# Window attention on one core: scores from 32-channel row groups in two pairs, unnormalised probabilities, row sums on TensorE

## The chip, the cores and the metric

The kernel runs on one core of one Trainium2 chip. The metric is the device time of one execution in microseconds (us). Three executions of the kernel before took 4200.9, 4207.64 and 4209.31 us; their median is 4207.64 us.

## The reference, cut to what matters

One block of a network on an image batch x of shape (8, 128, 56, 56). Its first half is window attention, its second a spectral token mixer (causal convolution with 16 filters by Fourier transforms). The change touches only the attention.

```python
# per image: 49 windows of 64 tokens (7 x 7 windows of 8 x 8), 128 channels = 8 heads of 16
proj = xw @ W_qkv + b_qkv                      # xw: the normalised image, by windows
q_win, k_win = q.mean over tokens, k.mean over tokens
r_idx = top_k(q_win * SCALE @ k_win.T, 4)      # the 4 windows whose keys each window reads
k_sel, v_sel = k[r_idx], v[r_idx]              # 256 tokens for each window
attn = softmax(q_h * SCALE @ k_sel.T, axis=-1) # per window and head: 64 x 256
o = attn @ v_sel                               # per window and head: 64 x 16
out = (o + lepe) @ W_o + b_o                   # lepe: 3 x 3 depthwise convolution of v
```

## The kernel before, in words

Everything is fp32. The function `attention_and_dft` works through the eight images in one hardware loop (the last image stands behind it), and `filter_and_product` and `inverse_and_store` follow. An image has these stages, each engine with its own instruction stream and semaphores between them:

1. Queries and keys for seven rows of windows: two matmuls of 448 columns for each row (L456, L457). ScalarE writes `qT` (L585), VectorE writes `kT` (L709) and sums both over the tokens (L711, L714); then the routing logits, the best four (L718 to L724), and a DMA of the indices out and back (`route`).
2. Values, by channels (L468, evicted by ScalarE into `vpad`) and by tokens (L471, evicted by VectorE in two instructions a row into `vtok`, L729).
3. Attention over 49 windows, a hardware loop over rows of seven with the seven unrolled.
4. Output projection and residual (L443, L444, L702), norm, Fourier transform along the tokens and its store.

Heads are taken in four pairs `hp`; a pair has 128 score rows (two heads by 64 queries) and 256 key columns, one PSUM bank (`ps[:, hp]`, banks 0 to 3). GpSimd gathers the keys of the four routed windows and makes `qz`, a copy of the queries for each head in which all other channels are zero (L318, L321), so that one matmul over all 128 channels gives the scores of one pair. SyncE gathers the values by DMA (L272). For window w the chain is: scores (`scores`, L390) -> row maximum, negated (`maxima`, L650) -> exponential with its row sum (`exps`, L555) -> reciprocal and multiplication on VectorE for three pairs and on GpSimd for the fourth (L669, L674, L328) -> transposes on TensorE, two pairs (a = 0 or 1) into bank 4 + a (`transposes`, L404) -> copy to `probT` by ScalarE (L574 for a = 0, L578 for a = 1) -> values (`values`, L421), where pair `hp` writes 32 partitions of bank 6 or 7 for 128 columns -> even heads masked by ScalarE (L563), odd heads added by VectorE into `oT` (L681). VectorE also does one or two of the nine taps of the depthwise convolution in each window (`positional`, L660, L663).

The order is written out by hand. In the step of window w TensorE issues: all four score matmuls of w+1, transposes a=0 of w, values a=0 of w-1, transposes a=1 of w, values a=1 of w-1. ScalarE issues: exponentials of pairs 0 and 1 of w+1, copy a=0 of w, exponentials of pairs 2 and 3 of w+1, copy a=1 of w, even heads of w-1. Each transpose group waits until its bank has been copied out for the window before. An fp32 matmul has two records in the trace, a transpose has one.

Of the kernel before, what the change touches and what calls it, by code (L numbers as in the profile page):

```python
# [53 lines left out]
BUF = [0, 1, 0, 1, 0, 1, 2]  # L54


def constants():
# [7 lines left out]
    c["head_parity"] = np.stack([(np.arange(C) // HD) % 2 == h for h in range(2)]  # L65
                                + [np.arange(C) // HD == h for h in range(HEADS)], 1).astype(np.float32)
# [75 lines left out]
def attention_and_dft(nc, x_d, wqkv_d, bqkv_d, lepe_w_d, lepe_b_d, wo_d, bo_d, cst, x2_d, spec_d, route_d):  # L142

    with ExitStack() as ctx:
# [3 lines left out]
        def sem(name):  # L148
# [11 lines left out]
        qT = sb("qT", [C, T])  # L160
        kT = sb("kT", [C, T])
        vpad = sb("vpad", [C, HW + 2, HW + 2])
        vtok = sb("vtok", [WT, NWIN, C])
        oT = sb("oT", [C, T])
        utok = sb("utok", [NA, RF, C])
# [3 lines left out]
        bqs = sb("bqs", [C, 1])  # L169
# [4 lines left out]
        hpar = sb("hpar", [C, 2 + HEADS])  # L174
# [7 lines left out]
        ksel = sb("ksel", [C, NW, TOPK * WT])  # L182
        vsel = sb("vsel", [C, NW, 2, C])
        qz = sb("qz", [C, NW, HEADS, WT])
        nmax = sb("nmax", [C, 3, NHP])
        rsum = sb("rsum", [C, 3, NHP])
        rinv = sb("rinv", [C, 3, NHP])
        prob = sb("prob", [C, 3, NHP, TOPK * WT])
        probT = sb("probT", [C, 3, 2, 2, 2, C])
        oeven = sb("oeven", [C, 3, WT])  # L190
        ustage = sb("ustage", [NFA, 2, 4, 512])
# [9 lines left out]
        gathered, s_ready, max_done, exp_done, t_ready, t_evac0, t_evac1, norm_last = map(  # L201
            sem, ("gathered", "s_ready", "max_done", "exp_done", "t_ready", "t_evac0", "t_evac1", "norm_last"))
        pv_done, rinv_done, norm_done, even_done, o_evac, lepe_done = map(
            sem, ("pv_done", "rinv_done", "norm_done", "even_done", "o_evac", "lepe_done"))
# [4 lines left out]
        v_gathered = [sem(f"v_gathered{u}") for u in range(NW)]  # L209
# [16 lines left out]
        def outputs(i):  # L226
            return ps[:, 6 + i % 2, 0:C]
# [12 lines left out]
        with nc.Block() as block:  # L240
            @block.sync
            def _(sp):
                for s in (x2_stored, route_stored, *u_stored):
                    sp.sem_inc(s, 16 * FREE)
                def load_image(b):
# [13 lines left out]
                    (qspread[:].rearrange("p a b -> p (a b)"), cst["quarter_spread"]), (ident[:], cst["ident"]), (mean_mat[:], cst["mean_mat"]), (hpar[:], cst["head_parity"]),  # L259
                    (dft[:].rearrange("p a b -> p (a b)"), cst["dft"]),  # L260
# [3 lines left out]
                assert len(loads) == 15  # L264


                def gather_values(b, w, i):

                    routed = load_route(w, mybir.EngineType.SP)
                    sp.wait_ge(pv_done, NWIN * b + w + 1)  # L270
                    for j, n in enumerate(routed):
                        sp.dma_start(vsel[(j % 2) * WT:(j % 2 + 1) * WT, i, j // 2, :],  # L272
                                     vtok[:, bass.ds(n, 1), :].rearrange("p a c -> p (a c)")).then_inc(v_gathered[i], 16)

                def whole_image(b, final):
# [6 lines left out]
                    sp.wait_ge(vt_done, 14 * b + 14)  # L282
                    alone(sp)
                    with sp.Fori(0, NW) as g:
                        for i in range(NW):
                            gather_values(b, g * NW + i, i)
# [19 lines left out]
            def _(pool):  # L306
                nc.gpsimd.memset(vpad[:], 0.0).then_inc(ready0, 1)
                nc.gpsimd.memset(epsc[:, 0:1], EPS_C).then_inc(ready0, 1)
                nc.gpsimd.memset(epsc[:, 1:2], EPS_T).then_inc(ready0, 1)
                pool.wait_ge(consts_loaded, 16 * 15)  # L310

                def gather(b, w, i):

                    u = i
                    gw = NWIN * b + w
# [15 lines left out]
                def whole_image(b):  # L331
# [4 lines left out]
                    for i in range(NW):  # L336
                        if i >= 5:
                            normalise_last(b, i - 5, i - 5)
                        gather(b, i, i)
# [11 lines left out]
            def _(pe):  # L351
# [56 lines left out]
                def values(b, g, i, a):  # L408
# [14 lines left out]
                    if a == 1:  # L423
                        last.then_inc(pv_done, 1)
# [1041 lines left out]
```

## Time and profile before

| | us |
|---|---|
| median of three runs | 4207.64 (4200.9 to 4209.31) |
| the profiled execution | 4190.71 |
| its span, first to last instruction | 4188.9 |
| TensorE busy | 3849.7 (92%) |
| VectorE busy | 2939.2 (70%) |
| ScalarE busy | 2153.5 (51%) |
| GpSimd busy | 1323.3 (32%) |

The span is what the trace covers; the run's own time is 1.8 us more. PE is TensorE's matmul row, PEld its weight loads, DVE VectorE, ACT ScalarE, POOL GpSimd, SPq the DMA issues of SyncE. Starts are in us from the start of the span. A record of a matmul ends when its result is in PSUM, so records overlap where matmuls are pipelined; the distance from start to start tells the rate.

### The profile page before, as it was taken

How to read it: one execution, taken by the hardware profiler on the slowest of the kernel's cores; microseconds unless marked ns; L12 is line 12 of the kernel's file. 1: busy time of each engine (PE TensorE's matmuls, PEld its weight loads, DVE VectorE, ACT ScalarE, POOL GpSimd, SP SyncE). 2: the span in 40 equal slices, each digit the busy share in tenths (PEclk: the TensorE clock that was granted, in tenths of full speed). 3: DMA queues.
4: the chain of work that ended last, by engine and by line, in shares of the span. 5: the costliest groups of instructions: out<-in, count | busy, mean ns of one | idle time of the engine just before them, and what ended most of it. 6: DMA issues, size and time to landing. Idle time of an engine off the chain costs nothing. (4 is left out here: it accounts for less than half of the span.)

```text
span 4188.9 us, 128001 instructions
## 1 busy us (share of the span) xinstructions
PE 3849.7 (92%) x44378; PEld 2756.1 (66%) x44378; DVE 2939.2 (70%) x6662; ACT 2153.5 (51%) x5925; POOL 1323.3 (32%) x2666
## 2 busy tenths in 40 slices
PE   8999999999999999999999997589999999995799
PEld 5765765765765765775775773078888888883455
DVE  6986986986985985995995994956666666662122
ACT  4754763763763773772772772545555555551000
POOL 3732742741741751750660660101111111110000
PEclk9999999999999999999999998979999999997899
DMA  1111111101101101101111114312222222213553
GB/s 34 35 31 58 35 31 57 36 19 69 36 20 67 37 22 65 37 23 63 38 25 62 36 26 88 68 39 60 60 60 60 60 61 63 63 55 128 175 171 129
DMA packets 263878, 241.38 MB, mean 58 GB/s; under 512 B 38345, under 2 KB 247573, under 8 KB 254075
## 3 DMA queue, kind: packets, MB, share of 16 engines
q1 hardware_dynamic: 262283, 222.37, 18.6%
q10 hardware_dynamic: 1152, 12.85, 0.7%
q8 instruction: 310, 5.08, 0.5%
q14 instruction: 133, 1.09, 0.1%
HBM read 105.63 MB, written 78.08 MB: 44 GB/s over the span
## 5 line engine op out<-in xcount | busy, mean ns | idle before, releaser
L555 ACT ACTIVATE prob<-ps,nmax 128x256 f32<-128x256 f32 x1568 | 729.8, 471 | 297.6 <-DVE nmax L650 296.6
L390 PE MATMUL ps<-ksel,qz 128*128 128x256 f32 x3136 | 779.9, 392 | 12.9 <-DVE vtok L729 12.9
L1302 DVE COPY gf<-psb 128x512 f32<-128x512 f32 x800 | 515.5, 686 | 323.1 <-PE psb L1134 315.1
L1241 ACT ACTIVATE gf<-psb 128x512 f32<-128x512 f32 x800 | 435.2, 595 | 445.9 <-PE psb L1134 445.5
L318 POOL TENSOR_TENSOR qz<-qT,hpar 128x512 f32<-128x512 f32 x392 | 410.6, 1048 | 799.8 <-DMA route<-route_scratch 716.6
L390 PEld LDWEIGHTS ps<-ksel,qz 128*128 128x128 f32 x3136 | 561.5, 189 | 152.9 <-ACT prob L555 65.2
L650 DVE TENSOR_REDUCE nmax<-ps 128x1 f32<-128x256 f32 x1568 | 612.1, 416 | 44.6 <-PE ps L390 20.5
L674 DVE TENSOR_SCALAR prob<-prob,rinv 128x256 f32<-128x256 f32 x1176 | 524.3, 474 | 27.9
L421 PE MATMUL ps<-probT,vsel 128*32 128x128 f32 x6272 | 494.9, 279 | 39.6 <-DVE oT L681 28.1
L321 POOL COPY ksel<-kT 128x64 f32 x1568 | 528.4, 381 | 0.0
L404 PE MATMUL ps<-ident,prob 128*128 128x128 f32 x3136 | 492.7, 280 | 22.6 <-DVE prob L674 16.8
L1134 PEld LDWEIGHTS psb<-vcur,ms 114*128 114x128 bf16 x12800 | 400.7, 98 | 103.3 <-issue 101.3
L404 PEld LDWEIGHTS ps<-ident,prob 128*128 128x128 f32 x3136 | 359.1, 141 | 147.0 <-issue 68.1
L1134 PE MATMUL psb<-vcur,ms 114*128 114x64 bf16 x12800 | 444.8, 193 | 5.2 <-issue 4.4
L1142 PE MATMUL psb<-gf,ux 128*32 128x128 f32 x12672 | 431.2, 276 | 7.2 <-issue 7.1
L328 POOL TENSOR_TENSOR prob<-prob,rinv 128x256 f32<-128x256 f32 x392 | 252.6, 644 | 544.5 <-DVE rinv L669 544.5
L421 PEld LDWEIGHTS ps<-probT,vsel 128*32 128x32 f32 x6272 | 287.1, 109 | 173.4 <-issue 134.2
L1407 PE MATMUL psc<-idft,yin 114*128 114x392 f32 (+1 forms) x896 | 308.7, 507 | 74.9 <-DMA idft<-const_idft_dram 53.2
L663 DVE SCALAR_TENSOR_TENSOR xn<-vpad,lw,xn (+1 forms) x448 | 345.3, 771 | 12.6 <-DVE xn L660 0.2
L1142 PEld LDWEIGHTS psb<-gf,ux 128*32 128x32 f32 x12672 | 322.6, 109 | 34.0 <-issue 10.4
L1407 PEld LDWEIGHTS psc<-idft,yin 114*128 114x128 f32 (+1 forms) x896 | 174.7, 196 | 209.2 <-issue 52.2
L555 ACT ACTIVATION_READ_ACCUMULATOR prob<-ps,nmax 128x1 f32 x1568 | 310.2, 198 | 0.0
(123 smaller groups left out, 4319.0 us busy)
## 6 DMA issues: line engine op xcount, KB each, us to landing
vsel<-vtok SPq DMA_DIRECT2D x1568, 32.0 KB, 1.8
spectrum_scratch<-ustage SPq DMA_DIRECT2D x32, 792.0 KB
xin<-spectrum_scratch SPq DMA_DIRECT2D x49, 512.0 KB, 5.1
product_scratch<-zst SPq DMA_DIRECT2D x49, 512.0 KB, 3.6
yin<-product_scratch SPq DMA_DIRECT2D x48, 456.0 KB
xs<-in_x_dram SPq DMA_DIRECT2D x8, 1568.0 KB, 6.4
x_scratch<-xs SPq DMA_DIRECT2D x8, 1568.0 KB, 5.2
x<-x_scratch SPq DMA_DIRECT2D x8, 1568.0 KB, 21.7
```

The lines of the kernel that those rows point to most:

```text
L321: last = nc.gpsimd.tensor_copy(ksel[:, u, j * WT:(j + 1) * WT], kT[:, bass.ds(n * WT, WT)])
L390: nc.tensor.matmul(ps[:, hp, 0:TOPK * WT], qz[:, u, 2 * hp:2 * hp + 2, :], ksel[:, u, :], start=True, stop=True).then_inc(s_ready, 1)
L404: last = nc.tensor.transpose(ps[:, 4 + a, (2 * h + kt) * C:(2 * h + kt + 1) * C], prob[:, u, 2 * a + h, kt * C:(kt + 1) * C], ident[:])
L421: last = nc.tensor.matmul(outputs(i)[32 * hp:32 * hp + 32, :], vsel[:, i, kt, 32 * hp:32 * hp + 32], probT[:, BUF[i], a, h, kt, :], start= ...
L555: nc.scalar.activation(prob[:, u, hp, :], ps[:, hp, 0:TOPK * WT], ACT.Exp, bias=nmax[:, u, hp:hp + 1], accum_out=rsum[:, u, hp:hp + 1]).th ...
L650: nc.vector.tensor_reduce(nmax[:, u, hp:hp + 1], ps[:, hp, 0:TOPK * WT], AX.X, ALU.max, negate=True).then_inc(max_done, 1)
L674: nc.vector.tensor_scalar(prob[:, u, hp, :], prob[:, u, hp, :], rinv[:, u, hp:hp + 1], None, ALU.mult).then_inc(norm_done, 1)
L1134: last = nc.tensor.matmul(ps[:, 2 + blk % 4, 64 * e:64 * e + 64], ms[:, odd, 8 * blk + e, :], vcur[:, z, odd, :], start=True, stop=True)
L1142: last = nc.tensor.matmul(ps[32 * g:32 * g + 32, 6 + f, i * C:(i + 1) * C], turned(z, f, jl, 2 * odd + c), gf[:, odd, f * 2 * JL + 2 * jl ...
L1241: nc.scalar.activation(dst, src, ACT.Copy).then_inc(g_evac1, 1)
L1302: nc.vector.tensor_copy(dst, src).then_inc(g_evac0, 1)
L1407: last = nc.tensor.matmul(ps[:, r, 0:NI], yin[0:n, z, t, r * C:(r + 1) * C], idft[0:n, r, t, :], start=(t == 0), stop=(t == NFT - 1))
```

## The change

- **Scores.** `qz` now holds, for each window, the queries twice (`qz[:, w, 0]` with the odd heads zeroed, `qz[:, w, 1]` with the even ones), written by ScalarE at the projection by two ACTIVATEs with a scale per channel; the GpSimd copy is gone. Pair `hp` takes only its own 32 channels: 32 rows of the array, 128 columns, 256 keys.
- **Order.** The scores of pairs 0 and 1 and those of pairs 2 and 3 are issued apart, with transposes between.
- **Softmax.** The row sums of `exps`, the reciprocal of them and the multiplications (L669, L674, L328) are gone. The maximum is one VectorE instruction for two banks.
- **Values.** `vtok` and `vsel` hold the value channels twice, with odd and with even heads zeroed. 16 matmuls of 64 columns give the values and 16 more with a mask of ones (`spar`) the row sums, spread over the same partitions; `hp` is the innermost loop. VectorE takes the reciprocal of 64 columns and multiplies (`inverse_sum`, `normalise`); the even and odd head instructions are gone.
- **Loops and buffers.** The 49 windows are unrolled inside the loop over images. Keys and values have 4 buffers instead of 7, `prob` and `probT` 2 instead of 3. `qz` and `prob` share memory with `utok` and `ustage` of the Fourier stage. `vtok` is cleared once by GpSimd at the start.

```diff
 # TensorE
+                def scores(b, w, a):
+                    gw = NWIN * b + w
+                    if a == 0:
+                        pe.wait_ge(gathered, gw + 1)
+                    pe.wait_ge(exp_done, 4 * gw + 2 * a + 2)
+                    for hp in range(2 * a, 2 * a + 2):
+                        rows = slice(32 * hp, 32 * hp + 32)
+                        nc.tensor.matmul(ps[:, hp, 0:TOPK * WT], qz[rows, w].rearrange("p s t -> p (s t)"), ksel[rows, w % NBUF, :],
                                          start=True, stop=True).then_inc(s_ready, 1)
+                def transposes(b, w, a):
+                    gw = NWIN * b + w
+                    pe.wait_ge(exp_done, 4 * gw + 2 * a + 2 + 4)
                     if a == 0:
                         pe.wait_ge(t_evac0, gw + FREE)
                     else:
                         pe.wait_ge(t_evac1, gw + FREE)
...
+                def values(b, w):
+                    gw, u = NWIN * b + w, w % NBUF
+                    pe.wait_ge(v_gathered[u], 16 * (gathers(u) * b + TOPK * (w // NBUF + 1)))
+                    pe.wait_ge(o_evac, gw + 1)
+                    pe.wait_ge(t_evac0, gw + 1 + FREE)
+                    pe.wait_ge(t_evac1, gw + 1 + FREE)
+                    for total in range(2):
                         for kt in range(2):
+                            for eo in range(2):
+                                for hp in range(NHP):
+                                    rows = slice(32 * hp, 32 * hp + 32)
+                                    last = nc.tensor.matmul(ps[rows, 6 + w % 2, total * WT:(total + 1) * WT],
+                                                            spar[:, eo, :] if total else vsel[:, u, kt, eo, rows],
+                                                            probT[:, w % 2, hp, kt, eo * WT:(eo + 1) * WT],
+                                                            start=(kt == 0 and eo == 0), stop=(kt == 1 and eo == 1))
+                    last.then_inc(pv_done, 1)
...
+                    for k in range(NWIN + 2):
+                        for a in range(2):
+                            if k < NWIN:
+                                scores(b, k, a)
+                            if 0 <= k - 1 < NWIN:
+                                transposes(b, k - 1, a)
+                        if k >= 2:
+                            values(b, k - 2)
 # ScalarE
+                def exps(b, w, a):
                     gw = NWIN * b + w
+                    for hp in range(2 * a, 2 * a + 2):
+                        if hp % 2 == 0:
+                            act.wait_ge(max_done, 2 * gw + hp // 2 + 1)
+                        nc.scalar.activation(prob[:, w % 2, hp, :], ps[:, hp, 0:TOPK * WT], ACT.Exp,
+                                             bias=nmax[:, w % 2, hp:hp + 1]).then_inc(exp_done, 1)
+
+                def transposed(b, w, a):
+                    gw = NWIN * b + w
+                    if w >= 2 and a == 0:
+                        act.wait_ge(pv_done, gw - 1)
+                    act.wait_ge(t_ready, 2 * gw + a + 1)
+                    nc.scalar.activation(probT[:, w % 2, 2 * a:2 * a + 2].rearrange("p a b c -> p (a b c)"), ps[:, 4 + a, :],
+                                         ACT.Copy).then_inc(t_evac1 if a else t_evac0, 1)
...
+                        for eo in range(2):
+                            nc.scalar.activation(qz[:, k * NW:(k + 1) * NW, eo, :], ps[:, 2 * (k % 2), 0:ROW].rearrange("p (w t) -> p w t", w=NW),
+                                                 ACT.Identity, bias=bqs[:, eo:eo + 1], scale=qscale[:, eo:eo + 1]).then_inc(q_done, 1)
...
+                    for k in range(NWIN + 2):
+                        for a in range(2):
+                            if k >= 2:
+                                transposed(b, k - 2, a)
+                            if k < NWIN:
+                                exps(b, k, a)
 # VectorE
+                def maxima(b, w):
+                    gw = NWIN * b + w
+                    for a in range(2):
+                        dve.wait_ge(s_ready, 4 * gw + 2 * a + 2)
+                        nc.vector.tensor_reduce(nmax[:, w % 2, 2 * a:2 * a + 2], ps[:, 2 * a:2 * a + 2, 0:TOPK * WT], AX.X, ALU.max,
                                                 negate=True).then_inc(max_done, 1)
+                def inverse_sum(b, w):
+                    dve.wait_ge(pv_done, NWIN * b + w + 1)
+                    nc.vector.reciprocal(rinv[:, w % 2, :], ps[:, 6 + w % 2, WT:2 * WT]).then_inc(rinv_done, 1)
+                def normalise(b, w):
+                    dve.wait_ge(rinv_done, NWIN * b + w + 1)
+                    nc.vector.tensor_tensor(oT[:, w * WT:(w + 1) * WT], ps[:, 6 + w % 2, 0:WT], rinv[:, w % 2, :], ALU.mult).then_inc(o_evac, 1)
...
+                        nc.vector.tensor_reduce(qsum[:, k * NW:(k + 1) * NW], qz[:, k * NW:(k + 1) * NW].rearrange("p w s t -> p w (s t)"),
                                                 AX.X, ALU.add).then_inc(sums_done, 1)
...
+                            for eo in range(2):
+                                nc.vector.tensor_tensor(heads_of(vtok[:, k * NW + odd:k * NW + odd + 2 * n - 1:2, eo, :], eo),
...
+                    for k in range(NWIN + 3):
+                        if k < NWIN:
+                            maxima(b, k)
+                        if k >= 3:
+                            inverse_sum(b, k - 3)
+                        if k < NWIN:
+                            positional(b, k // NW, ([0, 1], [2], [3], [4], [5], [6], [7, 8])[k % NW])
+                        if k >= 3:
+                            normalise(b, k - 3)
```

## Rows read from the trace of the kernel before

**Rows 1.** The page: busy time by engine.

```profile
PE 3849.7 (92%) x44378; PEld 2756.1 (66%) x44378; DVE 2939.2 (70%) x6662; ACT 2153.5 (51%) x5925; POOL 1323.3 (32%) x2666
```

**Rows 2.** Three stretches: length; busy PE, PEld, DVE, ACT, POOL; PEclk; DMA, GB/s.

```profile
2730.00:2765.00 35.00, 35.00 (x366) 35.00 (x366) 17.20 (x23) 11.24 (x21) 0.00 (x0) 0.50 0.00 1
391.00:601.00 210.00, 200.77 (x1568) 150.91 (x1568) 198.17 (x553) 160.59 (x540) 136.54 (x269) 1.00 0.13 31
...
366.00:368.00 2.00, 2.00 (x6) 0.87 (x5) 2.00 (x5) 0.64 (x2) 0.00 (x0) 1.00 0.00 0
```

**Rows 3.** Timeline of one window step (start, length, engine, line, operation).

```profile
465.91 1.99 PE L390 MATMUL ps<-ksel,qz 128*128 128x256 f32 x8
...
467.74 0.60 PE L404 MATMUL ps<-ident,prob 128*128 128x128 f32 x4
...
468.27 0.64 PE L421 MATMUL ps<-probT,vsel 128*32 128x128 f32 x8
...
468.84 0.66 PE L404 MATMUL ps<-ident,prob 128*128 128x128 f32 x4
...
469.43 0.64 PE L421 MATMUL ps<-probT,vsel 128*32 128x128 f32 x8
...
469.99 1.99 PE L390 MATMUL ps<-ksel,qz 128*128 128x256 f32 x8
```

**Rows 4.** Timeline: first scores of that image, and its change to the projection.

```profile
391.86 2.51 PE L390 MATMUL ps<-ksel,qz 128*128 128x256 f32 x10 [1.63 <-DVE vtok L729]
...
599.43 0.60 ACT L578 ACTIVATE probT<-ps 128x512 f32<-128x512 f32 x1 [0.56 <-PE ps L404]
...
600.07 0.37 PEld L421 LDWEIGHTS ps<-probT,vsel 128*32 128x32 f32 x8 [0.36 <-ACT probT L578]
...
601.46 1.02 PE L443 MATMUL ps<-oT,wo 128*128 128x448 f32 x2 [0.74 <-DVE oT L681]
```

**Rows 5.** Groups by line: count, busy us, mean ns of one.

```profile
L555 ACT ACTIVATE prob<-ps,nmax 128x256 f32<-128x256 f32 x1568 | 729.8, 471 | 297.6 <-DVE nmax L650 296.6
L650 DVE TENSOR_REDUCE nmax<-ps 128x1 f32<-128x256 f32 x1568 | 612.1, 416 | 44.6 <-PE ps L390 20.5
L669 DVE RECIPROCAL rinv<-rsum 128x2 f32<-128x2 f32 x784 | 120.9, 154 | 0.2
L644 DVE RECIPROCAL rstd<-std 4x112 f32<-4x112 f32 x112 | 93.4, 834 | 26.9 <-ACT std L548 26.9
L681 DVE SCALAR_TENSOR_TENSOR oT<-ps,hpar,oeven 128x64 f32 (+1 forms) x392 | 107.3, 274 | 7.1 <-ACT oeven L563 7.1
L663 DVE SCALAR_TENSOR_TENSOR xn<-vpad,lw,xn (+1 forms) x448 | 345.3, 771 | 12.6 <-DVE xn L660 0.2
```

**Rows 6.** Timeline of the projection of queries and keys, then of values (VectorE, ScalarE).

```profile
362.78 1.16 ACT L585 ACTIVATE qT<-ps,bqs 128x448 f32<-128x448 f32 x2 [3.08 <-PE ps L456]
...
364.51 0.67 DVE L709 TENSOR_SCALAR kT<-ps,bk 128x448 f32<-128x448 f32 x1
365.10 0.61 DVE L711 TENSOR_REDUCE qsum<-qT 128x7 f32<-128x448 f32 x1
...
366.15 0.68 DVE L709 TENSOR_SCALAR kT<-ps,bk 128x448 f32<-128x448 f32 x1
...
388.28 1.27 DVE L729 TENSOR_TENSOR vtok<-ps,bvrow 64x512 f32<-64x512 f32 x2 [0.71 <-PE ps L471]
```

**Rows 7.** Timeline of TensorE in the second function: four column groups in turn.

```profile
3001.36 1.08 PE L1142 MATMUL psb<-gf,ux 128*32 128x128 f32 x32
3002.37 0.20 PE L1134 MATMUL psb<-vcur,ms 114*128 114x64 bf16 x1
```

**Rows 8.** Weight loads of L915 (two row groups in turn), ns min/median/max.

```profile
L915 PEld LDWEIGHTS psb<-lagw,lagr x14: 312/312/312, 2734.8 to 2735.9; 32*114 32x114 f32 x14
```

**Rows 9.** Timeline of the start.

```profile
0.78 2.90 POOL L307 MEMSET vpad<- 128x3364 f32 x1 [0.29 <-POOLq L1454]
...
11.38 1.83 PE L365 MATMUL ps<-xs,mean_mat 128*128 128x448 f32 x2 [11.38 <-ACT bqs L530]
```

More of the change, by code:

```diff
@@ L53 @@
 FREE = 1
-BUF = [0, 1, 0, 1, 0, 1, 2]
+NBUF = 4
 def constants():
@@ L64, in constants @@
     c["quarter_spread"] = np.repeat(np.eye(4, dtype=np.float32), C, axis=1)
-    c["head_parity"] = np.stack([(np.arange(C) // HD) % 2 == h for h in range(2)]
-                                + [np.arange(C) // HD == h for h in range(HEADS)], 1).astype(np.float32)
+    c["head_parity"] = np.stack([(np.arange(C) // HD) % 2 == h for h in range(2)], 1).astype(np.float32)
+    c["sum_parity"] = np.broadcast_to(np.stack([(np.arange(32) // HD) % 2 == h for h in range(2)]).astype(np.float32)[None],
+                                      (C, 2, 32)).reshape(C, 64).copy()
     n, f = np.arange(NA), np.arange(NFA)
@@ L173, in attention_and_dft @@
         mean_mat = sb("mean_mat", [C, C])
[L174 removed]
+        hpar = sb("hpar", [C, 2])
+        spar = sb("spar", [C, 2, 32])
         dft = sb("dft", [NA, 2, NFA])
@@ L208, in attention_and_dft @@
         passed = sem("passed")
-        v_gathered = [sem(f"v_gathered{u}") for u in range(NW)]
+        v_gathered = [sem(f"v_gathered{u}") for u in range(NBUF)]
         u_stored = [sem("u_stored0"), sem("u_stored1")]
@@ L224, in by_image, with heads_of, gathers @@
             return v.rearrange("p (n y x) -> p y n x", y=WS, n=NW)
-        def outputs(i):
-            return ps[:, 6 + i % 2, 0:C]
+        def heads_of(v, eo):
+            return v.rearrange("p w (h e c) -> p w h e c", h=NHP, e=2)[:, :, :, eo, :]
+        def gathers(u):
+            return TOPK * len(range(u, NWIN, NBUF))
         NGROUP, LAG = 16, 4
@@ L281, in whole_image @@
                     alone(sp)
-                    sp.wait_ge(vt_done, 14 * b + 14)
+                    sp.wait_ge(vt_done, 28 * b + 28)
                     alone(sp)
-                    with sp.Fori(0, NW) as g:
-                        for i in range(NW):
-                            gather_values(b, g * NW + i, i)
+                    for w in range(NWIN):
+                        gather_values(b, w)
                     sp.wait_ge(x2_ready, 7 * b + 7)
@@ L404, in transposes @@
                             last = nc.tensor.transpose(ps[:, 4 + a, (2 * h + kt) * C:(2 * h + kt + 1) * C],
[L405 removed]
+                                                       prob[:, w % 2, 2 * a + h, kt * C:(kt + 1) * C], ident[:])
                     last.then_inc(t_ready, 1)
[L408 to L424 removed]
@@ L426, in window_row @@
-                def window_row(b, g, first, final):
-                    for i in range(NW):
-                        w = g * NW + i
-                        more = not (final and i == NW - 1)
-                        before = not (first and i == 0)
-                        pg, pi = (g, i - 1) if i else (g - 1, NW - 1)
-                        if more:
-                            scores(b, w + 1, (i + 1) % NW, (0, 1, 2, 3))
-                        for a in range(2):
-                            transposes(b, w, i, a)
-                            if before:
-                                values(b, pg, pi, a)
+                def values(b, w):
[5 more added lines that the diff above has]
+                    for total in range(2):
+                        for kt in range(2):
+                            for eo in range(2):
[6 more added lines that the diff above has]
+                    last.then_inc(pv_done, 1)
```

227 lines of the change are left out of this document (55 added, 172 removed).

## The prediction

> **What bounds the kernel now.** I read the page first: TensorE is busy 92% of the span, VectorE 70%, ScalarE 51% [rows 1]. Then the attention stretch of one image by windows of time: of 210 us TensorE is busy 200.77, and the granted clock is 1.00, its upper level of 2.4 GHz [rows 2]. Then one step of one window in the timeline [rows 3]. Score matmuls start at 465.91 and again at 469.99, so a step takes 4.08 us. TensorE fills it alone: scores 1.83 (465.91 to 467.74), transposes a=0 0.53, values a=0 0.57, transposes a=1 0.59, values a=1 0.56; sum 4.08. No wait in it is longer than a change of shape costs (about 0.09 to 0.1 beyond the pace of the columns). From the first scores of an image to its projection it is 601.46 - 391.86 = 209.6 us [rows 4], 49 x 4.28: the 0.20 over 4.08 comes from fill, drain and the windows with two taps, in which VectorE is late. So TensorE's order and amount of work are the bound, and I have to ask of the change two things: how much TensorE work is left, and whether its new order still lets it run without a wait.
>
> **TensorE's work after.** From rows 3 I take 0.109 us for a pass of 128 columns, 0.216 for one of 256, 0.10 for a first load that nothing hides, and 0.163 from the last column to the result (eight score passes end at 1.99, the columns at 1.83).
> - Scores of two pairs. They lie in two row groups. If these run side by side, the columns take 0.107 + 2 x 0.216 = 0.54 us, with 0.02 between the two and 0.09 for the change of shape 0.65. If not, 0.107 + 4 x 0.216 + 0.09 = 1.06. The only row groups of the trace are L915's: two in turn, 366 records in 35.00 us, 0.096 each, at half the clock [rows 2, 8]. One load of 114 columns in 0.096 at half the clock would be faster than the 0.10 to 0.11 that 128 take here at the full clock; 0.193 for each, two at a time, fits. I take side by side.
> - Transposes, as before: 0.59 to the next shape, twice.
> - Values and sums: 32 matmuls, 64 records of 64 columns, four column groups in turn. L1142 does the like: 32 records of 128 columns, the same 4096 columns, start at 3001.36, and the next shape at 3002.37, 1.01 us [rows 7]. With 32 more starts I take 1.03. Upper end: its records start 1.01 / 32 = 0.03 apart at most; if the record and not the column were the limit, 64 x 0.0273 + 0.14 = 1.89.
>
> TensorE's sum is 2 x 0.65 + 2 x 0.59 + 1.03 = 3.51 us, 0.57 less than 4.08. On work alone the change wins.
>
> **The order after.** In step k TensorE issues scores(k, 0), transposes(k-1, 0), scores(k, 1), transposes(k-1, 1), values(k-2). Transposes(k-1, 1) write bank 5, and wait until ScalarE has copied out transposes(k-2, 1). ScalarE's order in step k is: copy(k-2, 0), the two exponentials of (k, 0), copy(k-2, 1), the exponentials of (k, 1). So copy(k-2, 1), whose data were there a step ago, stands behind exponentials that need the scores of this very step. Behind the waiting transposes stand values(k-2) and the scores of k+1, in TensorE's own order. That closes a circle within one step:
> - scores(k, 0) to their result: 0.107 + 2 x 0.216 + 0.163 + 0.02 = 0.72, and 0.04 to hand over (ScalarE's copy ends at 600.03, the load starts at 600.07 [rows 4]): 0.76. Ends: 0.70, and 1.19 if the row groups take turns.
> - maximum over two banks, 512 columns: 0.416 for 256 and 0.61 for 448 give 1.0 ns a column [rows 5, 6]; 0.68, hand-over 0.04: 0.72.
> - two exponentials to the start of the copy: one lasts 0.471, and two ACTIVATEs of 448 columns (0.63 each) last 1.16, so the next starts 0.10 before the end; 2 x 0.37 = 0.74. The accumulator read is gone. Ends: 0.70 and 0.94 (no overlap).
> - copy: 0.60, hand-over 0.04: 0.64 [rows 4].
> - transposes(k-1, 1) to the start of the values: 0.59.
> - values to the start of scores(k+1, 0): 1.03.
>
> Sum: 0.76 + 0.72 + 0.74 + 0.64 + 0.59 + 1.03 = 4.48 us a step. Nothing of it overlaps; TensorE stands about 1.0 us ahead of transposes(k-1, 1). With all short ends it is 4.33.
>
> **What lies beside it.** VectorE: two maxima 1.36, reciprocal of 64 columns 0.54 (0.154 for 2, 0.834 for 112, so 6.2 ns a column), one tap 0.77, product 0.27: 2.9, or 3.7 with two taps [rows 5]. With two taps it ends 0.7 us into the next step, before the scores at 0.76: the windows that now cost extra become free. ScalarE: 4 x 0.37 + 2 x 0.60 = 2.7. GpSimd loses the queries' copy and the fourth multiplication. The removed multiplications, even and odd heads are worth nothing here: none is in the circle. The gather by DMA has double the bytes and runs two or more steps ahead; GpSimd's key copies do too.
>
> **The sum per image.** The circle holds for steps 2 to 48, 47 x 4.48 = 210.6. Two steps of fill without a copy, each 0.76 + 0.72 + 0.94: 4.8. Drain, from the last copy a=1: 0.6 + 0.59 + two values 2.06 + result and hand-overs 0.3 + reciprocal 0.54 + product 0.3: 4.4. Together 219.8 against 209.6: +10.2.
> Ahead of the attention VectorE has no gap in the projection (kT, qsum, ksum from 364.51 to 366.15, 1.64 a row [rows 6]). The sum over queries now reads 896 columns for 448: +0.45, seven times +3.2. The value eviction takes four instructions for two, with half the columns each: TensorE paces it (a gap of 0.71 before each), and only the last row's 0.4 shows. So +3.6. The second ACTIVATE for the queries (0.53) has room within 2.1 us, and the Fourier store that its fifth row waits for (some 8 us after the first at 362.78) moves no more bytes at 366 to 368 [rows 2, 6].
> At the start GpSimd clears `vtok`, 12544 columns; 3364 take 2.90 [rows 9], so 10.8 us, and everything waits: the first matmul moves from 11.38 to about 15.6, +4.
> Total: 8 x (10.2 + 3.6) + 4 = +114 us on the profiled execution's 4190.71 (span 4188.9), 4305. The runs' median is 16.9 above that execution; so 4207.6 + 114 = 4322.
>
> **Rivals.**
> A. *The work counts, not the order* (the other side). If ScalarE's copy of a=1 were done before the transposes are due, the step would be TensorE's 3.51, 0.97 less: 47 x 8 x 0.97 = 365 off, 3957. For it: the copy's input is ready a step early. Against: ScalarE executes in order, and the exponentials stand ahead of it. In between, the kernel gets faster once the circle is under 4.48 - 114 / 376 = 4.18 us, which is 0.15 under all my short ends. 0.08 for both.
> B. *Row groups take turns.* Circle +0.43, 376 x 0.43 = +162: 4484. For it: L915 doesn't show long moves of two groups at once. 0.10. The Trainium skill (TensorE: Matmul & The Clock Gate, Measured speedup vs the span model) gives 3.07 times for four row tiles with 512 columns, so it speaks against B; no run here shows that figure.
> C. *The value records are limited one by one*: 1.89 for 1.03, +323: 4645. For it: nothing in the trace of four groups starts faster than 0.0273 on average [rows 7]. Against: L1142's pace is just that of its columns, and so doesn't tell. 0.10. The same page (Wait — 56ns, not 53.3ns?) says that starts of small matmuls never come closer than about 25 ns; by that rule 64 starts would be an estimated 1.6 us, and the kernel slower still than my forecast.
> D. *The clock falls.* L915's short 32-row matmuls kept TensorE busy for all of 35 us, and the granted clock was 0.50, 1.2 GHz; in attention before it was 1.00 [rows 2]. If the step with its 1 us of waiting and half-used rows ran at the lower level, scores would cost 0.55, transposes 0.5 and values 0.95 more: +2.0, 376 x 2.0: 5070. Against: in attention longer moves and all four column groups are at work. 0.07.
>
> **Numbers.** Forecast 4322, chance 0.65, its own range 4250 to 4420 (the step 4.33 to 4.7). Range with B and C: 4235 to 4660. A measurement of this kernel tells about 0.2% (8 us) from no change. Faster 0.09 (A, and the lower tail), within 0.2% 0.02, slower 0.89.
>
> **What would show it.** In the timeline after: a step of about 4.5 us in all windows, two taps or not; TensorE idle some 1 us ahead of the transposes a=1, released by ScalarE's copy of a=1, which starts right behind two exponentials; ScalarE waiting for the maximum of pairs 0 and 1; records of two pairs' scores 0.02 apart, 0.216 between passes; values of about 0.9 us; qsum about 1.06 long; the first matmul at 15 to 16. The forecast is wrong if copies of a=1 run before the exponentials, if the step is near 3.5 or if the granted clock in attention is under 1.00.

## The result, and the profile after

The kernel is slower: 4408.51 us, median of four runs (4405.03 to 4413.33), against 4204.48 for the kernel before beside it; ratio 1.0485, 95% interval 1.0467 to 1.0503. The profiled execution took 4410.87 us with a span of 4409.0, so the span is 220.1 longer. The forecast was 4322 with +114. The time lies in the forecast's own range and 86 us above its point. The circle that it named is the bound. The span grew 106 us more than forecast. Some 66 of them are the granted clock, which the forecast took as full throughout the attention, 30 are a mis-sized link of the circle, and 10 the rest.

The page of the kernel after (as in [rows 1, 5]; the second line is the granted TensorE clock in 40 slices, in tenths; for groups: count, busy us, mean ns, idle before and what ended it; `shared` is `prob`, L534 the exponentials, L617 the maximum, L391 the transposes, L542 the copies to `probT`):

```profile
PE 3707.7 (84%) x63194; PEld 2535.1 (57%) x63194; DVE 2438.9 (55%) x4422; ACT 1911.2 (43%) x4024; POOL 476.1 (11%) x1882
...
PEclk8998999999898999899899899788999999997899
...
L534 ACT ACTIVATE shared<-ps,nmax 128x256 f32<-128x256 f32 x1568 | 656.2, 470 | 832.2 <-DVE nmax L617 831.3
L617 DVE TENSOR_REDUCE nmax<-ps 128x2 f32<-128x512 f32 x784 | 541.5, 692 | 786.2 <-PE ps L379 786.2
L391 PE MATMUL ps<-ident,shared 128*128 128x128 f32 x3136 | 525.4, 293 | 381.2 <-ACT probT L542 380.4
...
L542 ACT ACTIVATE probT<-ps 128x512 f32<-128x512 f32 x784 | 466.2, 597 | 7.8 <-PE ps L391 7.8
```

All four engines are less busy than before, and the span is longer. In the attention no engine is busy throughout: in the third window below TensorE, the busiest, has 153.80 of 200 us. ScalarE waits 831.3 us for VectorE's maximum, VectorE 786.2 for the scores, TensorE 380.4 for ScalarE's copy ahead of the transposes. Three engines that wait for each other are a circle. Here is one turn, the timeline of the kernel after:

```profile
125.60 0.70 PE L379 MATMUL ps<-ksel,shared 32*128 32x256 f32 x4
...
126.23 0.66 PE L391 MATMUL ps<-ident,shared 128*128 128x128 f32 x4
126.37 0.69 DVE L617 TENSOR_REDUCE nmax<-ps 128x2 f32<-128x512 f32 x1 [1.55 <-PE ps L379]
...
126.82 0.70 PE L379 MATMUL ps<-ksel,shared 32*128 32x256 f32 x4
127.10 0.84 ACT L534 ACTIVATE shared<-ps,nmax 128x256 f32<-128x256 f32 x2 [2.02 <-DVE nmax L617]
...
127.83 0.60 ACT L542 ACTIVATE probT<-ps 128x512 f32<-128x512 f32 x1
...
128.54 0.42 PEld L391 LDWEIGHTS ps<-ident,shared 128*128 128x128 f32 x4 [1.42 <-ACT shared L534]
128.57 0.63 PE L391 MATMUL ps<-ident,shared 128*128 128x128 f32 x4 [1.05 <-ACT probT L542]
...
129.12 0.49 PEld L406 LDWEIGHTS ps<-probT,vsel 128*32 128x32 f32 x32 [0.17 <-issue]
...
129.60 0.63 PE L406 MATMUL ps<-probT,spar 128*32 128x64 f32 x32
130.16 0.30 PEld L379 LDWEIGHTS ps<-ksel,shared 32*128 32x128 f32 x4
```

Read it by starts. Scores of pairs 0 and 1 at 125.60; maximum 126.37 (0.77); exponentials 127.10 (0.73); copy a=1 127.83 (0.73), ending 128.43; the transposes' load 128.54 (0.11 to hand over); values 129.12 (0.58); next scores 130.16 (1.04). Sum 4.56 us, against 4.08 in [rows 3]. The matmul records before 128.57 end 1.05 earlier: that is TensorE's pause. The scores of pairs 2 and 3, at 126.82, don't matter: their maximum is only needed for exponentials behind the copy.

Four windows of time in the kernel after (columns as in [rows 2]) show the rest of the story, the granted clock:

```profile
205.00:235.00 30.00, 24.03 (x470) 16.86 (x472) 15.42 (x31) 15.04 (x36) 4.60 (x24) 0.83 0.22 53
235.00:255.00 20.00, 15.64 (x332) 10.22 (x328) 11.91 (x24) 10.75 (x26) 3.06 (x16) 1.00 0.24 58
...
450.00:650.00 200.00, 153.80 (x3516) 104.14 (x3516) 116.64 (x232) 111.90 (x264) 31.47 (x164) 1.00 0.25 61
...
436.00:440.00 4.00, 3.93 (x15) 2.21 (x15) 1.79 (x3) 2.04 (x5) 1.22 (x4) 0.50 0.41 98
```

Most of attention runs at 1.00 (2.4 GHz), but the first windows of each image run at 0.50 (1.2 GHz), and in five of eight images there are dips further on (first row), where steps take 5.1 to 5.8 us, three even 6.37, instead of 4.56. Over the attention of all eight images the granted clock is 0.95 on average; in the kernel before it is 1.00 there.

**The account of the 220 us**, from starts in both timelines (first matmul; first queries-and-keys matmul, first scores and first projection matmul of each image):

| stretch | before | after | change | forecast |
|---|---|---|---|---|
| start, to the first matmul | 11.4 | 16.5 | +5.1 | +4 |
| queries and keys to first scores, 8 images | 250.4 | 286.6 | +36.2 | +29 |
| first scores to projection, 8 images | 1674.1 | 1855.8 | +181.6 | +82 |
| all else | | | -2.8 | 0 |

### The profile page after: what moved, and what is told of

It reads as the page before. It is cut to its first block and busy times, and to the rows that moved or that the text cites. A ratio compares the mean times of both kernels' runs of the same rounds, so it can differ in the third digit from the quotient of the medians.

```text
span 4409.0 us, 152574 instructions
## 1 busy us (share of the span) xinstructions
PE 3707.7 (84%) x63194; PEld 2535.1 (57%) x63194; DVE 2438.9 (55%) x4422; ACT 1911.2 (43%) x4024; POOL 476.1 (11%) x1882
## 5 line engine op out<-in xcount | busy, mean ns | idle before, releaser
L534 ACT ACTIVATE shared<-ps,nmax 128x256 f32<-128x256 f32 x1568 | 656.2, 470 | 832.2 <-DVE nmax L617 831.3
L617 DVE TENSOR_REDUCE nmax<-ps 128x2 f32<-128x512 f32 x784 | 541.5, 692 | 786.2 <-PE ps L379 786.2
L391 PE MATMUL ps<-ident,shared 128*128 128x128 f32 x3136 | 525.4, 293 | 381.2 <-ACT probT L542 380.4
L391 PEld LDWEIGHTS ps<-ident,shared 128*128 128x128 f32 x3136 | 344.4, 146 | 671.5 <-ACT shared L534 540.2
L379 PE MATMUL ps<-ksel,shared 32*128 32x256 f32 x3136 | 577.2, 449 | 26.5 <-DVE vtok L670 14.0
L542 ACT ACTIVATE probT<-ps 128x512 f32<-128x512 f32 x784 | 466.2, 597 | 7.8 <-PE ps L391 7.8
L379 PEld LDWEIGHTS ps<-ksel,shared 32*128 32x128 f32 x3136 | 246.0, 193 | 138.2 <-issue 89.5
L630 DVE SCALAR_TENSOR_TENSOR xn<-vpad,lw,xn 128x448 f32<-128x448 f32 x448 | 276.1, 616 | 4.0
L406 PE MATMUL ps<-probT,vsel 128*32 128x64 f32 x12544 | 269.4, 229 | 0.3
L406 PE MATMUL ps<-probT,spar 128*32 128x64 f32 x12544 | 262.6, 227 | 0.7 <-issue 0.5
```

Of the source, the lines that this page charges most:

```text
L379: nc.tensor.matmul(ps[:, hp, 0:TOPK * WT], qz[rows, w].rearrange("p s t -> p (s t)"), ksel[rows, w % NBUF, :], start=True, stop=True).then ...
L391: last = nc.tensor.transpose(ps[:, 4 + a, (2 * h + kt) * C:(2 * h + kt + 1) * C], prob[:, w % 2, 2 * a + h, kt * C:(kt + 1) * C], ident[:])
L406: last = nc.tensor.matmul(ps[rows, 6 + w % 2, total * WT:(total + 1) * WT], spar[:, eo, :] if total else vsel[:, u, kt, eo, rows], probT[: ...
L534: nc.scalar.activation(prob[:, w % 2, hp, :], ps[:, hp, 0:TOPK * WT], ACT.Exp, bias=nmax[:, w % 2, hp:hp + 1]).then_inc(exp_done, 1)
L542: nc.scalar.activation(probT[:, w % 2, 2 * a:2 * a + 2].rearrange("p a b c -> p (a b c)"), ps[:, 4 + a, :], ACT.Copy).then_inc(t_evac1 if ...
L617: nc.vector.tensor_reduce(nmax[:, w % 2, 2 * a:2 * a + 2], ps[:, 2 * a:2 * a + 2, 0:TOPK * WT], AX.X, ALU.max, negate=True).then_inc(max_d ...
```

## The experiments

Ratios are to the kernel before, run beside each on the same chip. "Attention" is the third row of the table above, the sum over eight images; "step" is the distance of undisturbed score groups; "clock" is the granted clock from 450 to 650 us (from 450 to 600 where marked *), a stretch of one image, and "all images" its mean over the attention of all eight.

| kernel | us | ratio (95%) | step | attention | clock | all images |
|---|---|---|---|---|---|---|
| before | 4204.48 | 1 | 4.08 | 1674.1 | 1.00* | 1.00 |
| changed | 4408.51 | 1.0485 (1.0467 to 1.0503) | 4.56 | 1855.8 | 1.00 | 0.95 |
| `copies_first` | 4018.6 | 0.9562 (0.954 to 0.9584) | 3.53 | 1447.4 | 0.98* | 0.96 |
| `four_scores` | 4530.19 | 1.0775 (1.0747 to 1.0804) | 4.56 | 1978.4 | 0.90 | 0.87 |
| `both_orders` | 3924.38 | 0.9338 (0.9317 to 0.936) | 2.7 to 4.1 | 1356.0 | 0.97* | 0.97 |
| `no_sums` | 4725.17 | 1.1244 (1.1221 to 1.1267) | 5.52 | 2169.0 | 0.53 | 0.50 |
| `filler` | 4394.52 | 1.0461 (1.0444 to 1.0479) | 4.56 | 1833.6 | 1.00 | 0.97 |
| `no_sums_filler` | 4207.06, one run | | 4.11 | 1656.3 | 0.98 | 0.97 |
| `act_inside` | 4752.16, one run | | 4.70 | 2190.5 | 0.75 | 0.77 |
| `act_outside` | 4480.67, one run | | 4.56 | 1919.8 | 0.88 | 0.90 |
| `inside_filler` | 4455.45, one run | | 4.70 | 1885.4 | 1.00 | 0.97 |
| `outside_filler` | 4394.71, one run | | 4.56 | 1834.4 | 1.00 | 0.97 |
| `half_qsum` | 4383.36, one run | | 4.56 | 1859.2 | 0.95 | 0.94 |
| `orders_start` | 3941.73 | 0.9386 (0.9371 to 0.9402) | 2.7 to 4.2 | 1362.1 | 0.97* | 0.97 |

**1. ScalarE's order alone** (`copies_first`).

```diff
                     for k in range(NWIN + 2):
                         for a in range(2):
                             if k >= 2:
                                 transposed(b, k - 2, a)
+                        for a in range(2):
                             if k < NWIN:
                                 exps(b, k, a)
```

> Only ScalarE's order in a step changes: both copies of transposes(k-2) stand before all exponentials of k. Theory (a circle within one step, 4.56 us: scores of pairs 0 and 1, maximum, two exponentials, copy a=1, transposes a=1, values): the circle is opened, the copy a=1 is done before its transposes are due, and the step falls to TensorE's own work, 2 x 0.65 + 2 x 0.59 + 1.03 = 3.51 to 3.6 us; 376 x 0.96 less, some 25 given back by VectorE in windows with two taps: about 4050 (3990 to 4090), faster than the kernel before the change. Rival (the work added for sums and doubled values is what costs, the order is harmless): no change, 4408 within 10.

It took 4018.6 us, 390 less than the changed kernel, with the same instructions. The timeline of `copies_first`, and one step as a window (length, busy PE, PEld, DVE, ACT, POOL, clock):

```profile
119.95 1.09 ACT L542 ACTIVATE probT<-ps 128x512 f32<-128x512 f32 x2
...
119.97 0.70 PE L379 MATMUL ps<-ksel,shared 32*128 32x256 f32 x4
...
121.47 0.84 ACT L534 ACTIVATE shared<-ps,nmax 128x256 f32<-128x256 f32 x2 [0.43 <-DVE nmax L618]
...
121.89 0.66 PE L391 MATMUL ps<-ident,shared 128*128 128x128 f32 x4
...
123.51 0.70 PE L379 MATMUL ps<-ksel,shared 32*128 32x256 f32 x4
```

```profile
119.97:123.50 3.53, 3.51 (x87) 2.38 (x80) 2.48 (x6) 2.65 (x8) 0.77 (x4) 1.00 0.35 86
```

Both copies run while the scores are still being computed; the transposes at 121.89 wait for nothing, and TensorE is busy 3.51 of 3.53 us. That is rival A's step, and the 3.51 of the forecast's sum. The circle is shown by this: one move of one instruction takes 1.03 us out of every step.

**2. TensorE's order alone, then both** (`four_scores`, `both_orders`).

```diff
                         for a in range(2):
                             if k < NWIN:
                                 scores(b, k, a)
+                        for a in range(2):
                             if 0 <= k - 1 < NWIN:
                                 transposes(b, k - 1, a)
```

> Only TensorE's order changes: scores of all four pairs, then both transposes, then values. Four row groups run at once, so TensorE's work falls by some 0.6 us a step; ScalarE's order stays. Theory (the circle): none of it shows, the step stays 4.56 and the time at 4408 (4390 to 4440; more idle time may bring more stretches at the lower clock, up to 60 us more). Rival (TensorE's work sets the step): 376 x 0.6 less, about 4180.

The step stays 4.56 where the clock is full, as the circle says; the issue "in two pairs between transposes" neither makes nor breaks it. But it is 122 us slower than the changed kernel, more than I had allowed for. A row of its timeline and its window:

```profile
502.50 0.63 PE L391 MATMUL ps<-ident,shared 128*128 128x128 f32 x4 [1.63 <-ACT probT L543]
```

```profile
450.00:650.00 200.00, 134.61 (x3205) 97.12 (x3204) 103.88 (x214) 103.55 (x246) 31.28 (x164) 0.90 0.24 57
```

TensorE's pause in one piece, 1.63 us for 1.05, goes with a lower clock: 0.87 for 0.95 over all images. That the one piece is the reason isn't shown, since the order of TensorE's work changed with it.

> Both changes of order at once: copies before exponentials on ScalarE, four score matmuls together on TensorE. Theory: with the circle open the saved TensorE work counts: TensorE about 2.9 us a step, VectorE 2.9 and 3.7 with two taps, ScalarE 2.7; the chain scores, two maxima, exponentials of pairs 2 and 3, copy a=0, transposes a=0 gives about 3.1 to 3.2: 4408 - 376 x 1.3 = 3920 (3870 to 3970). Rival (row groups take turns, so four together save nothing): as with the copies alone, about 4050.

3924.38 us, 6.6% under the kernel before: this version beats both kernels. TensorE's waits in the timeline of `both_orders` are now of another kind:

```profile
507.50 0.65 PE L406 MATMUL ps<-probT,vsel 128*32 128x64 f32 x32 [1.17 <-DMA vsel<-vtok]
...
511.89 0.32 PE L406 MATMUL ps<-probT,vsel 128*32 128x64 f32 x8 [1.62 <-DMA vsel<-vtok]
```

The gather of the values by DMA, which I had cost at nothing for the changed kernel, and rightly, is what is late next.

**3. Less work on TensorE** (`no_sums`: the 16 matmuls of the row sums are left out, and VectorE inverts the values instead, so the output isn't the reference's).

```diff
-                    for total in range(2):
+                    for total in range(1):
```

> Leaves out the 16 matmuls of the row sums; VectorE takes the reciprocal of the values instead, so the output isn't the reference's. All orders as in the changed kernel. Theory (the values are a link of the circle): 0.45 us less a step, 376 x 0.45 = 170: 4240 (4215 to 4265). Rival (TensorE waits 1 us in every step, so its work is covered): no change, 4408 within 10.

Both expectations missed: 4725.17 us, 317 slower with 6272 matmuls fewer. Its window says why, the clock. The first 16 us of the window lie ahead of the attention; in the attention the clock is 0.50 throughout, and all steps are 5.52 long.

```profile
450.00:650.00 200.00, 194.60 (x1629) 117.38 (x1627) 97.91 (x201) 94.12 (x209) 30.07 (x152) 0.53 0.20 47
```

PE's busy column, 194.60 for the changed kernel's 153.80, is no sign of more work: each record lasts longer at the lower clock.

**4. More work on TensorE, in its pause** (`filler`; `no_sums_filler` has both edits).

```diff
                                 scores(b, k, a)
+                            if a == 1 and 2 <= k < NWIN:
+                                pe.wait_ge(o_evac, NWIN * b + k - 1)
+                                for f in range(2):
+                                    nc.tensor.matmul(ps[:, 6 + k % 2, C:C + 256], ident[:], kT[:, 0:256], start=True, stop=True)
                             if 0 <= k - 1 < NWIN:
```

> Adds two fp32 matmuls of 128 rows, 128 columns and 256 moving columns (0.86 us) to each step, behind the scores of pairs 2 and 3, where TensorE waits for ScalarE's copy; their results are not read. Theory (circle of 4.56 us, plus stretches at the lower clock that come of TensorE's idle time): the step stays 4.56, the stretches of 5.0 to 5.8 us a step inside the attention go, each image's attention is about 228 or less in place of up to 238: 4408 less 30 to 60: 4350 to 4385, faster with more work. Rival 1 (TensorE's work sets the step): 376 x 0.86 more, 4730. Rival 2 (the circle alone, the clock has nothing to do with idle time): 4408 within 10.

A row of the timeline of `filler`, and its window:

```profile
501.83 1.13 PE L456 MATMUL ps<-kT,ident 128*128 128x256 f32 x4
```

```profile
450.00:650.00 200.00, 200.00 (x3668) 133.81 (x3671) 116.91 (x232) 111.98 (x265) 30.86 (x160) 1.00 0.25 59
```

With 0.86 us more TensorE work in nearly every step the steps stay 4.56, and no image has a dip: all eight take 227.9 to 229.6 us (changed: 227.9 to 237.8). So the dips cost about 32 us (1855.8 less 8 x 228.0), and work in TensorE's pause takes them away. The time, 4394.52, misses the expected range and is only 14 us under the changed kernel's; the ratios' intervals overlap, so the times alone don't show a gain. The traces do, and where the rest went: the attention is 22 us shorter (1833.6 for 1855.8) though each image's first windows, where the clock is 0.50 and the extra matmuls are in the way, are 1.5 us longer, and the queries-and-keys stretch is 4.5 longer in all (291.1 for 286.6).

> Leaves out the matmuls of the row sums as no_sums does (output not the reference's) and adds the two filler matmuls. no_sums alone took 4725 with the granted clock at its lower level nearly throughout the attention and steps of 5.52 us. Theory (the circle, and a clock that fell because TensorE had too little to do): clock 1.00 in the attention, step 4.56 - 0.45 = 4.11, time 4409 - 376 x 0.45 - 30 = 4210 (4185 to 4240). Rival (leaving the sums out slows the step by something other than the clock): 4700 or more, with steps of 5 us and above at the upper clock.

4207.06: as expected, 518 us less than `no_sums` for added work. The step is 4.11, so 16 matmuls of sums cost 0.45 in the circle, and the loss of `no_sums` was the clock's. The price of the lower level in the circle without the sums can be read here: 5.52 - 4.11 = 1.41 us a step.

**5. ScalarE's load, in the circle and beside it** (`act_inside`, `act_outside`: an extra copy of 64 columns, behind the exponentials of pairs 0 and 1 or of pairs 2 and 3; then the same two with the filler).

```diff
                                 exps(b, k, a)
+                                if a == 0:      # act_outside: a == 1
+                                    nc.scalar.activation(spare[:, k % 2], kT[:, 0:WT], ACT.Copy)
```

> Adds one ScalarE copy of 64 columns (about 0.22 us) to each step, between the exponentials of pairs 0 and 1 and the copy a=1. Theory (a link of the circle): each undisturbed step is 0.2 us longer, 4.56 to about 4.77, the time 4409 + 376 x 0.21 = 4490 (4470 to 4560, the upper part if the clock falls more often). Rival (ScalarE, at 43%, has room): 4409 within 15.

> The same added ScalarE copy, but behind the exponentials of pairs 2 and 3. Theory: outside the circle, the step stays 4.56 and the time 4409 within 15. Rival (ScalarE's load counts wherever it stands): the same as act_inside.

The steps at full clock are 4.70 and 4.56, longer inside the circle alone; both times miss their expected ranges and are far over what these steps make of them (4752 for the expected 4490, 4481 for 4409). The window of `act_inside`:

```profile
450.00:650.00 200.00, 165.29 (x2485) 110.66 (x2488) 97.74 (x201) 92.57 (x231) 28.51 (x144) 0.75 0.19 45
```

With the clock held by the filler the two theories separate:

> The changed kernel with both the two extra fp32 matmuls of 256 columns in TensorE's idle time and ScalarE's extra copy of 64 columns between the exponentials of pairs 0 and 1 and the copy a=1. Theory (a circle through ScalarE, its length independent of the clock dips): with the clock held by the extra matmuls every step is 4.77 to 4.80 us, as in the undisturbed steps of the run without them, against 4.56; 376 x 0.21 to 0.24 = +79 to +90 on 4394, so 4473 to 4484. Rival (the 343 us that this copy cost without the extra matmuls came from the step itself and not from the clock): over 4650.

> As the last one, but ScalarE's extra copy stands behind the exponentials of pairs 2 and 3, outside the circle. Theory: every step stays 4.56 us and the time is that of the extra matmuls alone, 4394, within 10; the 72 us that this copy cost without them were the clock. Rival (every instruction on ScalarE counts, since it is ScalarE's load that sets the step): as for the copy inside, 4473 to 4484.

Inside: 4455.45, a step of 4.70; outside: 4394.71, 4.56, the time of `filler` within 0.2 us. So 0.25 us of extra work on ScalarE costs 61 us in one place and nothing in the other. Inside it is less than I expected (+0.14 a step and not 0.21), and the timeline of `inside_filler` shows why: the next instruction starts 0.15 after the extra copy, not 0.25.

```profile
505.15 0.25 ACT L571 ACTIVATE spare<-kT 128x64 f32<-128x64 f32 x1
505.30 0.59 ACT L547 ACTIVATE probT<-ps 128x512 f32<-128x512 f32 x1
```

**6. The sum over the queries, and the start** (`half_qsum`: VectorE sums only the even heads' copy, so the routing uses half the channels; `orders_start`: `both_orders` with the clearing of `vtok` behind the constants).

```diff
-  ...reduce(qsum[...], qz[:, k * NW:(k + 1) * NW].rearrange("p w s t -> p w (s t)"), ...
+  ...reduce(qsum[...], qz[:, k * NW:(k + 1) * NW, 0], ...
```

```diff
                 nc.gpsimd.memset(vpad[:], 0.0).then_inc(ready0, 1)
-                nc.gpsimd.memset(vtok[:], 0.0).then_inc(ready0, 1)
                 nc.gpsimd.memset(epsc[:, 0:1], EPS_C).then_inc(ready0, 1)
                 nc.gpsimd.memset(epsc[:, 1:2], EPS_T).then_inc(ready0, 1)
+                nc.gpsimd.memset(vtok[:], 0.0).then_inc(vtok_clear, 1)
...
+                    dve.wait_ge(vtok_clear, 1)
                     dve.wait_ge(logit_ready, b + 1)
```

> The changed kernel, but VectorE's sum of the queries over the tokens reads only the even heads' copy, 448 columns for 896, as long as before the change (so the routing is computed from half the channels). Theory: of the 4.5 us that each image takes longer from its first matmul for queries and keys to its first scores, 7 x 0.45 = 3.2 are this sum, so that stretch goes from 35.8 to 32.6 us, and the time from 4408 to about 4382 (the clock's dips in attention can move it by 15). Rival (the second ACTIVATE for the queries, which VectorE waits for, is what takes the time): the stretch stays over 35 us and the time at 4408 within 15.

4383.36, and the stretch from queries and keys to the first scores falls from 35.8 to 31.5 us, more than the 32.6 expected: nearly all of what the change added there (+4.5) hangs on this one sum, and not on ScalarE's second ACTIVATE, which is still there. Timeline of the kernel after, then of `half_qsum`, one row of windows in each:

```profile
400.34 0.68 DVE L649 TENSOR_SCALAR kT<-ps,bk 128x448 f32<-128x448 f32 x1
400.93 1.08 DVE L651 TENSOR_REDUCE qsum<-shared 128x7 f32<-128x896 f32 x1
...
402.45 0.68 DVE L649 TENSOR_SCALAR kT<-ps,bk 128x448 f32<-128x448 f32 x1
```

```profile
396.91 0.67 DVE L649 TENSOR_SCALAR kT<-ps,bk 128x448 f32<-128x448 f32 x1
397.50 0.61 DVE L651 TENSOR_REDUCE qsum<-shared 128x7 f32<-128x448 f32 x1
...
398.55 0.67 DVE L649 TENSOR_SCALAR kT<-ps,bk 128x448 f32<-128x448 f32 x1
```

A row takes 2.11 us for 1.64, which makes 3.3 of the 4.5 for the seven rows. Some 1.4 (means of eight images; the stretch ahead of the rows is 0.1 shorter) lie between the routing logits and the first scores, where the values are projected and TensorE sets the pace: the granted clock there is 0.83 to 0.91 in the kernel after, and 0.90 to 1.00 in the kernel before and in `half_qsum`. How the longer sums bring the clock down there isn't shown.

> Both orders changed (ScalarE copies out both transpose banks before the exponentials, TensorE issues all four scores and then both transposes), and besides the clearing of vtok stands behind the small constants on GpSimd with a semaphore of its own, for which only VectorE waits ahead of its first use. Expected: first matmul at 11.4 for 16.5, the rest as before it: 3924 - 5 = 3919 (3910 to 3928). Rival (the start is covered by the loading of the constants anyway): first matmul not under 14, and 3924.

Its first matmul is at 12.06, 4.4 us earlier; ScalarE's table load no longer stands behind the clearing. The time, expected at 3910 to 3928, doesn't show it: five runs lay between 3920.57 and 3945.11, on another chip than `both_orders` (3920.76 to 3929.71). Whether the 4.4 us are gained stays open; both are clearly under the kernel before.

## Why the prediction was right or wrong, point by point

- **The bound after: a circle within one step through ScalarE's order.** Right, shown by experiment 1 (a reordering alone takes it out) and 5 (work in it counts, beside it not). TensorE's pause is 1.05, forecast "about 1.0".
- **The circle's terms.** Forecast 4.48, measured 4.56. Scores 0.77 (0.76), maximum 0.73 (0.72), exponentials to copy 0.73 (0.74), transposes to values 0.58 (0.59), values 1.04 (1.03). The mis-sized term is copy and hand-over, 0.71 for 0.64: the copy is 0.60, but the load follows after 0.11, not 0.04. I had taken the hand-over from the last copy of the attention before [rows 4], one single place. 47 x 0.08 x 8 = 30 us. The short ends that I gave add up to 4.38, not to 4.33, which changes nothing here.
- **Windows with two taps become free.** Right: the undisturbed steps are 4.56 whatever VectorE has to do.
- **Fill and drain, 9.2 an image.** Too small: an undisturbed image is 228.0, less 47 x 4.56 leaves 13.7. The scores of the first windows in the timeline of the kernel after:

```profile
431.44 1.00 PE L379 MATMUL ps<-ksel,shared 32*128 32x256 f32 x8 [1.77 <-DVE vtok L670]
...
433.86 1.22 PE L379 MATMUL ps<-ksel,shared 32*128 32x256 f32 x4 [1.41 <-ACT shared L534]
...
435.01 1.11 PE L391 MATMUL ps<-ident,shared 128*128 128x128 f32 x4
...
436.06 1.23 PE L379 MATMUL ps<-ksel,shared 32*128 32x256 f32 x4
...
437.21 1.11 PE L391 MATMUL ps<-ident,shared 128*128 128x128 f32 x4
...
438.25 1.22 PE L379 MATMUL ps<-ksel,shared 32*128 32x256 f32 x4
...
440.57 1.22 PE L379 MATMUL ps<-ksel,shared 32*128 32x256 f32 x4
...
442.77 1.08 PE L406 MATMUL ps<-probT,vsel 128*32 128x64 f32 x32
...
444.63 1.18 PE L379 MATMUL ps<-ksel,shared 32*128 32x256 f32 x4
```

  A pair of scores takes 1.22 here and 0.70 later: the clock is 0.50. I had priced the fill at full clock, 2.42 a step. The first step takes just that (431.44 to 433.86), the second 4.39 (to 438.25), in which TensorE goes from scores to transposes and back without a pause at the lower level, and the third 6.38 (to 444.63) for 4.56 at full clock. So the fourth window's scores start at 13.2 and not at 9.3, and the 3.8 between (1.97 and 1.82) are the clock. The step behind them has 0.5 more of it. Some 4.5 us an image, 36 us, all but 2 of them the clock. Why it is 0.50 there stays open: the kernel before starts its attention after a like wait (1.63 [rows 4], 1.77 here) and stays at 1.00.
- **The clock (rival D, 0.07).** It came true in small, and by the prediction's own list a granted clock under 1.00 in attention was a sign of its being wrong: over all images it is 0.95. Five of eight images have dips, 32 us in all, and the fill costs some 34 more. The forecast's sum has no term for either, and together they are its largest miss. Its trigger was misread: I argued from long moves and full column groups, but in the runs it goes with TensorE's pauses and the amount of its work, which I did not take apart: behind the fill it is 1.00 with the pause filled, 0.94 to 1.00 by image as changed, 0.86 to 0.90 with the pause in one piece, 0.50 with the sums left out. Its price, 2.0 us a step, was nearly right: the third step above, at 0.50, takes 6.38 for 4.56, so 1.82 (scores to their result 0.53 more, forecast 0.55; transposes 0.47 for 0.5; values 0.82 for 0.95). In `no_sums`, with half the values' work, it is the 1.41 of experiment 4. The Trainium skill (TensorE: Matmul & The Clock Gate, A second HAM failure mode: psum-queue depth-cycling) says that short pauses between groups of matmuls can make the clock swing between its two levels; by that page the rival should have had a larger chance, and the trace agrees (0.83 from 205 to 235 us, 1.00 after). What starts a dip at one window and not at another, with the same pauses, stays open.
- **Row groups side by side (against rival B).** Right: four records of two pairs last 0.70 with the way to the result; in turn they would need 0.107 + 4 x 0.216 + 0.163 = 1.13. In `both_orders` the eight records of all four pairs, from 120.64 us, last 0.86.
- **Values by their columns (against rival C).** Right: 64 records in 1.04 us. The Trainium skill's about 25 ns between starts (the same page, Wait — 56ns, not 53.3ns?) would have made it an estimated 1.6; the trace has 0.016 a record with four column groups in turn, so the measurement decides against using that figure here.
- **Queries and keys.** +4.5 an image for +3.6. The sum is 1.08 for 0.61 as forecast (1.06), and the seven rows grow by 3.3 (3.2). For the values behind them I had 0.4; there it is some 1.4, where the clock is lower (experiment 6). 7 us.
- **The start.** +5.1 for +4. The clearing took 10.55 (10.8 forecast); ScalarE's table load, 1.28, waits for it as well, and I had left it out:

```profile
3.58 10.55 POOL L313 MEMSET vtok<- 64x12544 f32 x1
...
14.28 1.28 ACT L504 ACT_TABLE_LOAD   x1 [14.28 <-POOL epsc L315]
...
16.48 1.83 PE L353 MATMUL ps<-xs,mean_mat 128*128 128x448 f32 x2 [16.48 <-ACT bqs L508]
```

- **The base.** I took the median of the runs, 16.9 above the profiled execution. With the fourth run of the result it was 4204.48, so the base was 3 us too high, and the error in the change itself is larger than the 86 us suggest: 220 on the span for 114 (204 by the medians, since the profiled execution before lay 14 us under its median and the one after 2 above). Of the missing 106: step 30, fill and drain 36, dips 32, queries and keys 7, start 1. So some 66 are the clock.

Rival A, the work and not the order, is false for the kernel as changed and true of what it could be: `copies_first` has its step, 3.53, but also the fill, the longer sum over the queries and the start, and came to 4018.6 for 3957.

## What to carry to other kernels

Before counting what an order of instructions overlaps, follow every engine's own queue once around: an instruction whose data are long there, behind one that waits for this step's result, closes a circle, and then only the circle's length counts, whichever engine is idle. Move the ready instruction to the front first; here that turned +4.9% into -4.4%, and TensorE's order with it into -6.6%. Cutting TensorE's work while something else is the bound can cost time through its clock, so read the granted clock in the windows of every variant before judging its edit.

## What the runs showed of the hardware

- Removing 16 of 32 matmuls of 64 columns from each step made the kernel 317 us slower, as the granted clock in attention went from 0.95 to 0.50; adding 0.86 us of matmuls of 256 columns to that one gave 518 us back.
- Filling a pause of TensorE with useless matmuls made the attention of eight images 22 us shorter (1833.6 for 1855.8), with the step at full clock unchanged at 4.56.
- Back-to-back instructions on ScalarE overlap by about 0.10 us: an ACTIVATE of 64 columns with a record of 0.25 us delays the next by 0.15.
- At the lower clock a circle loses only its TensorE part: a step of 4.11 became 5.52, one of 4.56 became 6.37, and neither twice as long.
